# z kept as token block by channel, opening and gate stage in another order, router logits added up transposed, top-k in two token halves

### What does this kernel compute?

```python
def reference(x, w_in, b_in, w_a, b_a, w_b, b_b, w_out, b_out, rw1, rw2, w1, w2, w3):   # x: 8 x 512 x 256
    z = einsum('bth,eh->bet', layernorm(x), w_in) + b_in          # 512 channels: two halves a, b of 256
    ca, cb = causal_dwconv(z[:, :256], w_a, b_a), causal_dwconv(z[:, 256:], w_b, b_b)   # 64 taps each
    cat = concat([ca * sigmoid(cb), cb * sigmoid(ca)])
    x = x + layernorm(einsum('bet,he->bth', cat, w_out) + b_out)
    h = layernorm(x)
    probs = softmax((silu(h @ rw1) @ rw2).transpose(0, 2, 1))     # 8 batches x 16 experts, over 512 tokens
    weight, token = top_k(probs, 64); weight /= weight.sum(-1)
    y = combine((silu(h[token] @ w1) * (h[token] @ w2)) @ w3 * weight)   # 16 experts, scatter-add
    return x + layernorm(y)
```

### Which lines change?

z is kept as half, window, channel: the 256 channels of a half lie side by side, the 64 windows of one channel 256 elements (1,024 bytes) apart. Writers of z and the transposes of the gate stage now touch neighbours; the matmuls of the convolution read, and the copies of its result write, at that distance. The slab copy is gone. In the opening TensorE first does 16 idle transposes, w_in is transposed before its mean is taken off, w_out is loaded late and transposed after the projection, and the raw weights lie where only the last two batches write. The last z tile is projected in two halves, and the first two chunks' shifts are done before it. w_out and b_out are centred, so that the first layernorm needs no mean; its scaling and the residual are one VectorE operation. The logits add up in one PSUM bank, transposed, with zero-padded rw2 as weights. Top-k runs on tokens 0 to 255 and 256 to 511 apart and merges; the tiles are taken in an order that ends all first halves first.

```diff
-LAST_STAGE = 7
+LAST_STAGE = 4
+HALF = T // 2
+RAW_BATCH = B - 2
+WARMERS = 16
-    zw = zw_t[:, :].rearrange("p (c w) -> p c w", w=W)
+    zw = zw_t[:, :].rearrange("p (a w c) -> p a w c", a=2, w=W)
+    def half_chunk(q, g):
+        return zw[:, 0, :, q * PAIRS + g * (PAIRS // 2):q * PAIRS + (g + 1) * (PAIRS // 2)].rearrange("p w c -> p c w")
+    def z_window(b, i):
+        return zw[:, :, b * NB + 2 * i + 1, :]
...
+        for _ in range(WARMERS):
+            pe.transpose(ps[:, 7, 0:P], ident[:, :], ident[:, :])
...
+        project_first()
+        turn_taps()
+        project(0, 0, range(1, 2))
+        turn_x(1, 1)
+        project(0, 0, range(2, 3))
+        pe.wait_ge(taps_out, 1)
+        project(0, 0, range(3, 4))
+        for b in range(1, B - 1):
+            projection(b, b % 2)
+        project(B - 1, 1, range(NT - 1))
+        project_last()
+        turn_wout()
...
                         op = pe.matmul(ps[a * BLK:(a + 1) * BLK, 2 * s + g, c * W:(c + 1) * W],
                                        hankel[s][:, :, a * PAIRS + cc],
-                                       zw[:, a * D + q * PAIRS + cc, :], start=True, stop=True)
+                                       zw[:, a, :, q * PAIRS + cc], start=True, stop=True)
...
-                op = pe.matmul(ps[:, 7, i * E:(i + 1) * E], r_act[:, i * P:(i + 1) * P], rw2_sb[:, :], start=True, stop=True)
+                op = pe.matmul(ps[:, 7, part * P:(part + 1) * P], rw2_pad[:, (B - 1 - b) * E:(B - 1 - b) * E + P],
+                               r_act[:, i * P:(i + 1) * P], start=b == 0, stop=b == B - 1)
...
-            act.activation(zw_t[:, bass.ds(q * (PAIRS * W) + PAIRS // 2 * W, PAIRS // 2 * W)], ps[:, 2 * s + 1, :],
-                           ACT.Copy).then_inc(conv_out_a, 1)
+            act.activation(half_chunk(q, 1), ps[:, 2 * s + 1, :].rearrange("p (c w) -> p c w", w=W), ACT.Copy).then_inc(conv_out_a, 1)
...
-            dve.tensor_copy(zw_t[:, bass.ds(q * (PAIRS * W), PAIRS // 2 * W)], ps[:, 2 * s, :]).then_inc(conv_out_v, 1)
+            dve.tensor_copy(half_chunk(q, 0), ps[:, 2 * s, :].rearrange("p (c w) -> p c w", w=W)).then_inc(conv_out_v, 1)
...
+            if q == NCH // 2:
+                centre_wout()
...
-            dve.tensor_copy(slab[s], src).then_inc(slab_ready, 1)
...
+        def add_residual(u, s):
+            dve.wait_ge(y_rstd, u + 1)
+            dve.wait_ge(xres_loaded[s], _landed(u, s))
+            for i in range(ST):
+                op = dve.scalar_tensor_tensor(x1_tile(u, i), ybuf[s][:, i, :], rstd[0][s][:, i:i + 1],
+                                              xres[s][:, i * D:(i + 1) * D], ALU.mult, ALU.add)
+            op.then_inc(x1_ready, 1)
...
+        def gate_step(n):
+            if _on(n, 2):
+                bias_y(n - 2, n % 2)
+            if _on(n, 3):
+                shift_of_h(n - 3, (n - 3) % 2)
+            if _on(n, 2):
+                stats_y(n - 2, n % 2)
+            if _on(n, 0):
+                gates(n, n % 2, 0)
+            if _on(n, 2):
+                moments(ST, 0, n % 2, n - 2, y_bn, y_stats)
+                terms(ST, 0, n % 2, n - 2, y_stats)
+            first_half(n, 0)
+            if _on(n, 0):
+                gates(n, n % 2, 1)
+            if _on(n, 2):
+                add_residual(n - 2, n % 2)
+                partial_x1(n - 2, n % 2)
+            first_half(n, 1)
+            if _on(n, 2):
+                moments(ST, 1, n % 2, n - 2, x1_bn, x1_stats)
+                terms(ST, 1, n % 2, n - 2, x1_stats)
+            first_half(n, 2)
             if _on(n, 4):
-                partial_x1(n - 4, s)
...
+                activate_router(n - 4)
...
+        search(1, 1, SEARCH)
+        dve.tensor_tensor(from_first, tops[:, 0, :], late_first, ALU.is_ge)
+        dve.scalar_tensor_tensor(gap, idx[:, 0, :], -float(HALF), idx[:, 1, ::-1], ALU.add, ALU.subtract)
+        dve.tensor_tensor(top, tops[:, 0, :], late_first, ALU.max).then_inc(top_ready, 1)
```

More of the change, by code:

```diff
@@ L76, in _hold, with _tiles, _pipeline @@
     eng.sem_inc(passed, 1)
-LAST_STAGE = 7
-STEADY = (LAST_STAGE, NS - 1)
+LAST_STAGE = 4
+HALF = T // 2
 def _on(n, stage):
[L85 to L93, removed]
+    return 0 <= n - stage < NS
+def _tiles(u):
+    return [(2 * (u % (B // 2)) + i, u // (B // 2)) for i in range(ST)]
+def _pipeline(step):
+    for n in range(-1, NS + LAST_STAGE):
+        step(n)
 def sandwich_kernel(nc, x, w_in, b_in, w_a, b_a, w_b, b_b, w_out, b_out, rw1, rw2, w1, w2, w3, out):
@@ L167, in late @@
         return zw_t[:, lo:lo + n]
-    pick = late(2 * T + 6 * CAP)
-    slab = [late(SB * D).rearrange("p (j c) -> p j c", c=D) for _ in range(2)]
+    pick = late(2 * T + 10 * CAP)
     gated = [late(CB * STOK).rearrange("p (c t) -> p c t", t=STOK) for _ in range(2)]
-    sig = [late(STOK) for _ in range(4)]
+    sig = [[late(STOK) for _ in range(4)] for _ in range(2)]
     xres = [late(ST * D) for _ in range(2)]
@@ L287, in early_windows, with later_windows, ahead_early, ahead_later @@
     def early_windows(q, lo, hi, first):
[L289 to L294, removed]
+        return zw[lo:hi, :, first::2, q * PAIRS:(q + 1) * PAIRS]
+    def later_windows(q, a, lo, hi, first):
+        part = zw[lo:hi, a, :, q * PAIRS:(q + 1) * PAIRS].rearrange("p (b w) c -> p b w c", w=NB)
+        return part[:, :, first:first + NB - 3:2, :]
+    AHEAD_C = SHIFT_AHEAD * PAIRS
+    def ahead_early(b0, b1, lo, hi, first):
+        return zw[lo:hi, :, b0 * NB + first:b1 * NB:2, 0:AHEAD_C]
+    def ahead_later(a, lo, hi, first):
+        part = zw[lo:hi, a, 0:(B - 1) * NB, 0:AHEAD_C].rearrange("p (b w) c -> p b w c", w=NB)
+        return part[:, :, first:first + NB - 3:2, :]
+    def ahead_later_last(lo, hi, first):
+        return zw[lo:hi, :, (B - 1) * NB + first:(B - 1) * NB + first + NB - 3:2, 0:AHEAD_C]
+    def half_chunk(q, g):
+        return zw[:, 0, :, q * PAIRS + g * (PAIRS // 2):q * PAIRS + (g + 1) * (PAIRS // 2)].rearrange("p w c -> p c w")
+    def x1_tile(u, i):
+        b, part = _tiles(u)[i]
+        return x_region[:, (b * NT + part) * D:(b * NT + part + 1) * D]
+    def z_window(b, i):
+        return zw[:, :, b * NB + 2 * i + 1, :]
     block = ctx.enter_context(nc.Block())
@@ L332, in _ @@
             load_x(b)
+        sp.wait_ge(xT_ready, XRING + 1)
+        sp.wait_ge(x_bn, XRING + 1)
+        sp.dma_start(raw_wout, w_out.rearrange("(k p) e -> p k e", p=P)).then_inc(wout_in, 16)
         def load_chunk(q, s):
@@ L382, in residual @@
             clear_sums(u)
-        _pairs(sp, 2, NS, residual)
+        for u in range(2, NS):
+            residual(u, u % 2)
         def load_weights(e, s):
@@ L454, in _ @@
         pad_before(B - 1)
[L456 to L473, removed]
+        def gate_step(n):
+            if _on(n, 2):
+                if n >= 4:
+                    _hold(pool, x1_ready, n - 3, pool_passed)
+                scalars(0, n % 2, ST, n - 2, y_stats, y_rstd)
+                if n >= 4:
+                    _hold(pool, h_ready, n - 3, pool_passed)
+                scalars(1, n % 2, ST, n - 2, x1_stats, x1_rstd)
         pool.wait_ge(conv_ready, 2 * NCH)
-        _pipeline(pool, gate_step)
+        _pipeline(gate_step)
         for e in range(2):
@@ L608, in _, with turn_taps @@
-        op.then_inc(wout_T, 1)
-        pe.wait_ge(win_lo_ready, 1)
-        def projection(b, s, first=False):
+            op.then_inc(win_T, 1)
+        pe.wait_ge(win_mean, 2)
+        for c in range(CB):
+            op = pe.transpose(ps[:, 6, c * P:(c + 1) * P], win_sum[:, c:c + 1].to_broadcast([P, P]), ident[:, :])
+        op.then_inc(win_mean_T, 1)
+        def turn_taps():
+            pe.wait_ge(wconv_in, 32)
+            for k in range(CB):
+                op = pe.transpose(ps[0:TAPS, 7, k * P:(k + 1) * P], raw_wab[:, k, :], ident[:, :])
+            op.then_inc(taps_T, 1)
@@ new lines, in turn_wout, with project_first @@
+        def turn_wout():
+            pe.wait_ge(wout_in, 16)
+            for c in range(CB):
+                for k in range(DB):
+                    op = pe.transpose(ps[:, 2 + c // 2, (c % 2) * D + k * P:(c % 2) * D + (k + 1) * P],
+                                      raw_wout[:, k, c * P:(c + 1) * P], ident[:, :])
+            op.then_inc(wout_T, 1)
+        def project_first():
+            at = slice(0, P)
+            for k in range(DB):
+                pe.wait_ge(win_hi_ready, k + 1)
+                pe.matmul(ps[:, 4, :], xT_hi[0][:, k, at], win_hi[:, k, :], start=k == 0, stop=False)
+            pe.wait_ge(xlo_ready, 1)
+            for k in range(DB):
+                pe.matmul(ps[:, 4, :], xT_lo[0][:, k, at], win_hi[:, k, :], start=False, stop=False)
+            for k in range(DB):
+                pe.wait_ge(win_lo_ready, k + 1)
+                op = pe.matmul(ps[:, 4, :], xT_hi[0][:, k, at], win_lo[:, k, :], start=False, stop=k == DB - 1)
+            op.then_inc(z_ready, 1)
@@ L612, in projection, with project_last @@
+        def project_last():
```

(226 more changed lines are left out.)

207 lines of the change are left out of this document (89 added, 118 removed).

### What does the profiler show before the change?

The page is one execution under the profiler, slowest core; times in us unless marked ns, Lnnn a source line. Parts: engine busy times, 40 slices in busy tenths (PEclk is TensorE's granted clock), DMA queues, the critical chain, the costliest instruction groups (busy, mean ns, idle before and its releaser), DMA issues.

```text
span 600.2 us, 10887 instructions
## 1 busy us (share of the span) xinstructions
PE 508.5 (85%) x3550; PEld 447.3 (75%) x3550; DVE 364.1 (61%) x787; ACT 311.9 (52%) x520; POOL 292.2 (49%) x285
## 2 busy tenths in 40 slices
PE   5999799978999997506999999999999999999200
PEld 4788699977778886404888888898888889989200
DVE  3887334359999885482655665555566554554284
ACT  3455544435656675512655556555546655543164
POOL 1234000004566555526246667666666766623677
PEclk9999899999999999556999999999999999999755
DMA  8561477620433346303536576555567755513775
GB/s 254 131 176 27 115 220 226 190 72 32 145 105 105 110 152 212 121 0 105 196 79 165 160 175 166 132 116 136 160 163 175 166 123 119 142 21 37 157 251 210
DMA packets 64639, 83.26 MB, mean 139 GB/s; under 512 B 9825, under 2 KB 51681, under 8 KB 63585
## 3 DMA queue, kind: packets, MB, share of 16 engines
q1 hardware_dynamic: 51648, 65.30, 34.8%
q0 software_dynamic: 12288, 16.79, 15.9%
q10 hardware_dynamic: 672, 0.79, 0.4%
HBM read 60.44 MB, written 21.36 MB: 136 GB/s over the span
## 4 chain that ended last, share of the span: by engine, by line
PE 67%; DVE 16%; issue 5%; POOL 4%; ACT 4%; DMA 3%; DVEq 0%; POOLq 0%; ACTq 0%
PE ps L567 50%; PE ps L637 9%; PE ps L739 2%; DVE bn L1030 2%; DVE zw L1143 2%; DVE zw L1136 2%; ACT zw L872 2%; POOL nmr L434 1%; PE ps L684 1%; PE ps L665 1%; DVE fin_bn L1320 1%; DMA ffn_sum<-yrow,rowT 1%; DVE mv L1037 1%; DVE idx L1217 1%; DVE zw L1212 1%
## 5 line engine op out<-in xcount | busy, mean ns | idle before, releaser
L1284 DVE TENSOR_TENSOR hid<-ps,silu 128x512 f32<-128x512 f32 x64 | 44.3, 692 | 115.0 <-PE ps L567 101.9
L431 POOL TENSOR_TENSOR rstd<-vare,mhalf 128x2 f32<-128x2 f32 (+1 forms) x40 | 30.6, 764 | 153.0 <-DVE vare L1045 153.0
L567 PE MATMUL ps<-rT_hi,w_hi 128*128 128x512 f32 x256 | 100.8, 394 | 1.4 <-DVE rT_lo L1274 1.4
L513 POOL DMA_INDIRECT ffn_sum<-yrow,sidx x48 | 77.5, 1615 | 47.4 <-ACT yrow L974 40.0
L567 PE MATMUL ps<-rT_lo,w_hi 128*128 128x512 f32 x256 | 100.5, 393 | 0.0
L567 PE MATMUL ps<-rT_hi,w_lo 128*128 128x512 f32 x256 | 100.4, 392 | 0.0
L567 PE MATMUL ps<-w_hi,hid_hi 128*128 128x256 f32 x256 | 73.6, 287 | 0.0
L567 PE MATMUL ps<-w_lo,hid_hi 128*128 128x256 f32 x256 | 72.4, 283 | 0.0
L567 PE MATMUL ps<-w_hi,hid_lo 128*128 128x256 f32 x256 | 72.4, 283 | 0.0
L960 ACT ACTIVATE silu<-ps 128x512 f32<-128x512 f32 x64 | 38.3, 598 | 54.9 <-PE ps L567 54.9
L505 POOL DMA_INDIRECT stage<-ffn_tokens,gidx x48 | 53.3, 1111 | 21.6 <-issue 11.0
(11 more groups left out here) (135 smaller groups left out, 1029.3 us busy)
## 6 DMA issues: line engine op xcount, KB each, us to landing
stage<-in_L_ffn_w SPq DMA_DIRECT2D x48, 512.0 KB, 5.0
x_region<-hankel_rows SPq DMA_DIRECT2D x16, 512.0 KB, 4.4
x_region<-in_L_attn_x SPq DMA_DIRECT2D x8, 512.0 KB, 5.2
x_region<-hankel_rows SPq DMA_DIRECT2D x32, 128.0 KB, 4.5
zw<-in_L_attn_x SPq DMA_DIRECT2D x16, 256.0 KB, 2.9
ffn_sum<-zeros SPq DMA_DIRECT2D x16, 256.0 KB, 2.4
ffn_tokens<-zw SPq DMA_DIRECT2D x16, 256.0 KB, 2.1
stage<-ffn_sum SPq DMA_DIRECT2D x8, 512.0 KB, 5.0
```

What stands on the lines that cost most here:

```text
L431: pool.tensor_tensor(rstd[k][s][:, 0:n], vare[k][s][:, 0:n], mhalf[:, 0:n], ALU.pow).then_inc(rstd_done, 1)
L513: pool.indirect_dma_start(out=acc_dram, out_offset=bass.IndirectOffsetOnAxis(ap=numbers[:, k:k + 1], axis=0), in_=yrow[s][:, k, :], in_off ...
L567: op = pe.matmul(o, a, m, start=n == 0, stop=n == len(todo) - 1)
L1284: dve.tensor_tensor(hid[f % 2][:, :], ps[:, 3 + 2 * (f % 2), :], silu[f % 2][:, :], ALU.mult).then_inc(hid_ready, 1)
```

### What were the times without the change?

| | us |
|---|---|
| time, median of 3 (601.99 to 604.48) | 604.41 |
| profiled execution, its own time | 602.16 |
| profiled execution, span | 600.2 |
| TensorE busy, of the span | 508.5 (85%) |
| VectorE busy | 364.1 (61%) |
| ScalarE busy | 311.9 (52%) |
| GpSimd busy | 292.2 (49%) |
| last matmul of the projection ends | 66.4 |
| convolution's matmuls | 70.25 to 126.9 |
| last output projection ends | 231.4 |
| search for the maxima | 249.7 to 266.6 |

### Did it help?

Run time went up by 1.8%.

The changed kernel takes 614.3 us (612.41 to 615.69, 4 runs) where the kernel before took 604.44 us in the same rounds: ratio 1.0177, interval 1.0154 to 1.02. It is slower by 1.8%; forecast were 581.5 us.

The account below looks back on a forecast made before the run. Stages before the experts shift the rest whole, with TensorE limiting the steady tiles: 4 + 2.5 + 4 + 6 + 1 + 7 = 24.5, overlap leaving 23 off 604.4, so 581.5 us. No range was given, only 644 us on the other side.

Parts of the forecast that it names:

- The Hankel weights are already read with a jump of 128 bytes and hide behind 55 ns, so I expect no change.: Convolution, 1024 matmuls in 56.6 us: reads that now jump 1,024 bytes were expected to cost nothing, 0 us.
- The strongest way to the other side: Convolution: strided moving reads pay the strided write's 0.96 ns per column, 63 us more, 644 us; large part about one in six.
- Copies back at about 1185 ns: Convolution: strided copies of the result cost what strided z writes cost, 1185 ns instead of 692, fitting a chunk's 3.5 us.
- Opening 4 us: Before the projection: moving the first z tiles' wait for the taps' store to a late batch saves 4 us.
- Junction to the convolution 2.5 us: Between projection and convolution: 3.85 us without a matmul shrink to about 1.5, saving 2.5 us.
- top-k 7 us: Top-k: 18.1 us of operations over 512 columns take about 0.6 of that over 256; less the merge, 7 us saved.
- Drain 1 us: End of the tile pipeline: it loses stages but takes in the first half's search, saving 1 us.
- 4 us at the gate stage's start: Start of the gate stage: without the first slab copy, 1337 ns, and with shorter stages, 4 us saved.
- 6 us from the pace of eleven or twelve tiles: Gate stage's steady part: TensorE limits at 6.3 us a tile instead of 6.8; eleven or twelve tiles save 6 us.

### Why the prediction missed

The main cause: the change put the 64 columns that each convolution matmul streams 1,024 bytes apart, and TensorE read columns more slowly at every pitch tried that is a multiple of 256 bytes (256, 512, 768 and 1,024) than at the others. The convolution went from 56.65 to 84.35 us, +27.7, where all the rest of the change gave 14.9 us back; that makes the span's 12.8 us. With the order of z put back, and the early wait for the taps' store that belongs to it, the kernel took 593.55 us, with a pitch of 1,040 bytes instead of 1,024 it took 593.93, both faster than before by 1.5 to 1.6%; with neighbouring columns of another tile read instead of z's, and the results still written 1,024 bytes apart, it took 589.67.

- *"The Hankel weights are already read with a jump of 128 bytes and hide behind 55 ns, so I expect no change."* This is the step that failed. The weights don't hide behind the matmul's 55 ns; they make it: with 64 neighbouring weights and neighbouring columns a matmul takes 2.0 us / 64 = 31 ns. Their jump showed what one jumping operand costs, and under these weights 128 bytes is a cheap pitch for the moving operand too (3.73 us for a chunk of 64 matmuls, 3.45 for neighbours); 256, 512, 768 and 1,024 bytes are not (4.7 to 4.95 us). One pitch was taken as proof for another.
- *The strongest way to the other side: the moving read pays 0.96 ns a column, 644 us.* The mechanism, a price on each column that is read, was the right one, and one in six for a large part of it was too low a chance for a price that nothing had measured. The price was 27.7 us / 65,536 columns = 0.42 ns, less than half. The 0.96 ns came from a write's price; VectorE writes the convolution's result 1,024 bytes apart in 1011 ns, 1,040 apart in 1124 ns, so writes don't follow the pitch as TensorE's reads do.
- *Copies back at about 1185 ns fit in the 3.5 us of a chunk.* Right: 1011 and 1026 ns, and with them in place but near columns read a chunk took 3.6 us.
- *Opening 4 us, because TensorE waits there for the first z tiles, which wait for the taps' store.* Measured 3.3, but the stretch that it was read from (13.6 to 29.0 us) had only 15.40 - 14.29 = 1.1 us without a matmul, so the size was in part luck. The first projection matmul also starts earlier, at 10.26 us instead of 13.64. With the order of z and the early wait both put back, TensorE stood still for 2.1 us from 18.3 us on and the projection ended at 65.9 us instead of 63.1; no run parts the two.
- *Junction to the convolution 2.5 us, top-k 7 us.* Measured 2.8 and 6.6; right. One search for maxima takes 0.43 us over 256 columns and 0.70 over 512, the 0.6 that was taken. *Drain 1 us:* 2.0.
- *4 us at the gate stage's start.* Only 0.7. The slab copy is gone, but the last ScalarE copy takes 1.03 us instead of 0.6, and TensorE turns the third tile, waiting 1.8 us for VectorE's gates, before it projects the first.
- *6 us from the pace of eleven or twelve tiles.* The pace is as forecast, 25.06 / 4 = 6.27 us a tile in the middle instead of 6.8, but the whole run of tiles took 94.6 us instead of 95.1. The kernel before worked its first four intervals in 23.4 us, 5.85 each, while the router's part had not yet begun, and its last three in 17.4 us, 5.8 each. Only the eight between them took 6.8. TensorE's work between first and last projection is the same, 88.2 and 88.8 us busy, and the kernel before was already near it. The middle's pace was multiplied over tiles that never had it.

The Trainium skill, "Advanced Engine Details and Errata", section "SBUF Cachelines", says that SBUF has 16-byte lines and that it takes at least two hits on a line to absorb the access time. The runs agree for TensorE's moving columns under neighbouring weights: 1 and 2 float32 apart 2.0 us a chunk, 3 apart 2.85, 4 apart 3.73, 16 apart 3.63. That is the first step of the cost. The second step, at 256 bytes and the three multiples of it that were tried, is what these runs showed beside it: 4.6 to 4.95 us a chunk.

Open: in the changed kernel a chunk takes 5.25 us, but 4.9 at the same pitch when every matmul reads the same stretch of a half of z that nothing writes meanwhile. The writes may be why, or the alternation between halves and channels; neither was tried apart. Only multiples of 256 bytes up to 1,024 were tried, and each in few chunks of a single execution. Nor do the runs show what in the memory has the period of 256 bytes.

### What carries over to other kernels?

When a new layout makes an engine jump, price the jump at its own pitch and on its own engine, and take a multiple of 256 bytes as suspect: here four elements of padding behind each row bought 21.4 of 27.7 us back. Ask whether an operand that "already jumps" is hidden or is the limit itself. And a gain of pace in the middle of a software pipeline is worth no more than the busy time of the engine that limits next allows over the whole stage, ends included.

### What did the runs show of the hardware?

- TensorE, fp32 matmuls of 64 columns with 64 weight columns, at a granted clock of 1.00 (the level of 2.4 GHz): 31 ns with both operands near; 55 ns with weights 128 bytes apart; 72 to 73 ns with near weights and moving columns 256 or 1,024 bytes apart (4.6 to 4.69 us / 64); 73 to 77 ns with weights 128 bytes apart and moving columns 256 to 1,024 bytes apart (4.7 to 4.95 us / 64), 82 ns in the changed kernel.
- So the convolution of the kernel before is limited by how its weights lie: 3.53 us a chunk where 2.0 were measured with near ones. But the 1.5 us are not to be had in each of the 16 chunks: the weights come in as 768 KB a chunk, and at 274 to 309 GB/s, the most that windows of that convolution moved, that is 2.5 to 2.9 us (an estimate), so 0.6 to 1.0 us a chunk. It was not tried.
- Writes of VectorE and ScalarE at 1,024 or 1,040 bytes apart take 1011 to 1136 ns for 512 elements against 692 and 597 ns to neighbours. Those at 1,024 bytes took at most 1.7 us of the convolution from TensorE.
